# Two score units at a time and K in the small bank: an attention layer with a quantised projection on eight cores

## The chip, the cores and the metric

One Trainium2 chip, eight cores. Each core works on one sample of the batch, with its own copy of the weights, and the cores do not talk to each other. The metric is the device time of the slowest core in microseconds (us). The engines of a core are TensorE (PE in the rows, its weight loads PEld), VectorE (DVE), ScalarE (ACT), GpSimd (POOL) and SyncE (SP), which only issues transfers.

## The reference

Input x is (8, 2048, 1024) in float32. One layer:

```
qkv = x @ W_qkv + b_qkv            # 16 heads of 64
q, k = layernorm(q), layernorm(k)  # over the 64 of a head
scores = q k^T / 8, masked: key after query, or 512 or more rows before it
out = softmax(scores) @ v
x1 = layernorm(x + out @ W_out + b_out)        # over 1024
xq = 8-bit quantisation, row by row, of x1 / rms(x1)
y = layernorm(x1 + xq @ (w_int8 * scale)^T + bias)
```

The window of 512 keys makes attention a band: a block of 512 queries sees the 512 keys of its own group and the 512 before.

## The kernel before, in words

A core's 2048 rows are 16 tiles of 128 rows, in four groups of 512. The 16 heads are eight pairs. The unit of the main loop is a **step** s = 0 to 31: pair c = s mod 8 of group g = s // 8. `LATE` is 29, so the loop at line 482 runs the steps 0 to 28; 29 to 31 and the tail are written out behind it and are not touched.

In a step several things are under way, each at another stage:

- *Attention of pair s.* In the first group it has three units, in the later groups five: `units` (line 46). A unit is 512 score columns for each of the two heads. `scores` (line 415) writes a unit to one of two score buffers `sc` of two banks each; ScalarE takes the exponential into one of four `pT` (`exp_unit`, line 979, line 990); GpSimd multiplies the mask onto its ends (`mask`, line 1175); `pv` (line 433) multiplies it with V into the two banks `ov`. The scores of a head are products over 64 rows of the array, those of the two heads lie in its two halves; all other products use all 128 rows.
- *The end of attention of pair s - 1.* Units 3 and 4 of a pair are multiplied with V in the next step. Then ScalarE makes the reciprocal sums (`denominators`, line 992; `rec`, line 1003) and VectorE scales the output into `qa` (`attn_out`, line 705, line 710). `pv(s, 0)` waits for `attn_out(s - 1)` (semaphore `s_at`, line 438), since it overwrites `ov`.
- *Q and K of chunk n = s + 3.* `z(n, 0)` and `z(n, 1)` (line 327) are the eight products each for Q and K of one pair. Both go to the small bank `d0`; ScalarE evicts each with its bias (`z_evict`, line 970); GpSimd squares (`square`, line 1160); `var` (line 350) sums the squares in bank `d1`; ScalarE takes a logarithm (`ln_var`, line 973) and, for both at once, the exponential that gives the reciprocal deviation (`rstd_qk`, line 1035). In the next step VectorE scales Q (`scale_q`, line 638), makes queries (`queries`, lines 645 and 650) and keys (`keys`, lines 661 and 666).
- *The shift of chunk n - 1.* Softmax is taken against an upper bound of each row instead of its maximum. GpSimd prepares a few keys (`guard_keys`, line 1201), `guard` (line 357) multiplies them into `d1`, VectorE takes the maximum and writes `crep` (`guard_max`, lines 679 and 686), `shift` (line 367) transposes that back into `d1`, and in the next step VectorE adds it to the queries (`shift_queries`, line 692, line 695). That frees `d1`.
- *V.* `v` (line 375) makes one half tile of V in `d0`; VectorE evicts it (`v_evict`, line 697, line 701).
- *One half layer of a tile.* From step 8 on, steps with c = 0 to 3 run the output projection of a tile of the previous group (`proj`, line 391, two halves), those with c = 4 to 7 the quantised product (`ffn`, line 403, two halves), all in `d0`. VectorE adds each half into the row in `xh` (`h_evict`, line 716, line 722; `y_evict`, line 765, line 771) with statistics behind it. One step later (c = 1 to 4) the first norm follows, two steps later (c = 2 to 5) largest value, scales and quantisation (`abs_max` line 741, `quant_scales` lines 748 to 755, `quantise` line 762), and a step after the quantised product the second norm (line 782). GpSimd adds the biases to the rows (`add_bias`, line 1217), that of the second layer once the tile is quantised.

PSUM is full: two score buffers of two banks, two `ov`, and the small banks `d0` and `d1`. What sets the order is the program of each engine, written out by hand: an engine works its queue strictly in order, and semaphores hold it until the other engine has come so far. `take(bank)` (line 322) waits until the last content of a small bank has been read.

In the steps 8 to 28, TensorE's order is scores 0, Q, products with V of units 3 and 4 of the pair before spread behind Q and K, and so on:

```
scores 0 | Q (d0) | pv 3 of s-1 | scores 1 | K (d0) | pv 4 of s-1 | var Q
scores 2 | V (d0) | var K | scores 3 | half layer 0 (d0) | pv 0, 1 | guard
scores 4 | half layer 1 (d0) | pv 2 | shift
```

VectorE's is: `scale_q`, `shift_queries`, `queries`, `keys`, (largest value, scales), `v_evict`, `attn_out`, (second norm, first norm), first addition, `guard_max`, (quantise), second addition. ScalarE takes an `exp`, then evictions and small steps, and so on in turn; GpSimd has mask 0, square of Q, mask 1, square of K, guard's keys, mask 2, mask 3, biases, mask 4.

## Time and profile before

| | |
|---|---|
| time, median of three runs | 567.8 us (567.13 to 569.61) |
| span of the profiled execution, slowest core | 565.7 us (all cores 561.1 to 565.7) |
| TensorE busy | 458.0 us, 81% |
| VectorE busy | 423.9 us, 75% |
| ScalarE busy | 376.3 us, 67% |
| GpSimd busy | 369.1 us, 65% |

The span runs from the first to the last instruction of the core; the time of a run includes what lies around it. An engine's busy share is a mean over stages of different kinds. A row of a timeline says when an instruction (or several alike) started, how long it took, and in brackets how long the engine had been idle and whose end released it. Busy times of products are modelled at their ends, so for those the text goes from start to start.

### The profile page before, as it was taken

What the parts mean: (1) busy time and instruction counts of PE and PEld (TensorE: products, weight loads), DVE (VectorE), ACT (ScalarE), POOL (GpSimd) and SP (SyncE); (2) the same over time, 40 slices, a digit from 0 to 9 for tenths busy, and PEclk for the clock granted to TensorE, in tenths of its full rate; (3) what the DMA queues carried; (4) which work ended last, traced back from release to release, by engine and by line L of the source; (5) the groups of instructions that cost most, each with busy time, mean ns of one, the idle gap of its engine ahead of it and who ended that gap; (6) DMA issues with size and microseconds to landing.
All of it is one profiled execution on the core that took longest, in us unless ns stands there. A gap on an engine that the chain in (4) does not pass through costs nothing.

```text
span 565.7 us, 9811 instructions; the slowest of 8 cores (561.1 to 565.7 us)
## 1 busy us (share of the span) xinstructions
PE 458.0 (81%) x2546; PEld 201.7 (36%) x2546; DVE 423.9 (75%) x693; ACT 376.3 (67%) x542; POOL 369.1 (65%) x422
## 2 busy tenths in 40 slices
PE   0676877878799898889999898989999896697683
PEld 0232333333344343334444343434444342233231
DVE  3579887574656888976777888977768988846894
ACT  1234566774757878766667888867667788573663
POOL 3255779654777778775777777785777877647331
PEclk9899899999999999999999999999999999889999
DMA  8698243994000001432220100031220011132203
GB/s 163 167 212 166 96 112 92 197 184 87 2 1 1 3 19 20 94 94 75 75 76 0 20 20 1 20 102 68 75 75 2 19 20 20 44 125 75 75 0 148
DMA packets 22291, 40.24 MB, mean 71 GB/s; under 512 B 13664, under 2 KB 15968, under 8 KB 20576
## 3 DMA queue, kind: packets, MB, share of 16 engines
q1 hardware_dynamic: 18864, 28.63, 15.5%
q0 software_dynamic: 3376, 11.01, 12.4%
q8 instruction: 23, 0.38, 0.3%
q14 instruction: 28, 0.23, 0.1%
HBM read 39.11 MB, written 8.39 MB: 84 GB/s over the span
## 4 chain that ended last, share of the span: by engine, by line
PE 35%; DVE 23%; issue 19%; ACT 14%; POOL 4%; DMA 3%; DVEq 1%; ACTq 0%; POOLq 0%; SPq 0%
PE d L344 9%; PE d L385 6%; PE ov L449 5%; PE d L410 4%; PE d L398 4%; DVE nrm L661 3%; PE sc L427 2%; ACT zbq L970 2%; ACT zbk L970 2%; ACT rec L1000 2%; ACT rec L998 2%; DVE vt L701 2%; DVE qa L710 2%; DMA xT<-xT 2%; DVE xh L771 1%
## 5 line engine op out<-in xcount | busy, mean ns | idle before, releaser
L1185 POOL TENSOR_TENSOR pT<-pT,cb_s 128x256 bf16<-128x256 bf16 x176 | 152.8, 879 | 62.4 <-ACT pT L990 62.2
L990 ACT ACTIVATE pT<-sc 128x1024 bf16<-128x1024 f32 x136 | 138.2, 1020 | 41.9 <-PE sc L427 41.0
L344 PE MATMUL d<-xT,wqk_s 128*128 128x512 bf16 x464 | 111.2, 383 | 26.9 <-ACT zbq L970 19.9
L449 PE MATMUL ov<-pT,vt 128*128 128x512 bf16 (+1 forms) x448 | 79.4, 300 | 6.4 <-POOL pT L1185 5.0
L344 PEld LDWEIGHTS d<-xT,wqk_s 128*128 128x128 bf16 x464 | 41.5, 98 | 84.3 <-issue 43.7
L1211 POOL TENSOR_SCALAR bd<-kT,hv 128x63 bf16<-128x63 bf16 (+1 forms) x128 | 60.6, 489 | 8.6 <-DVE kT L666 8.6
L385 PE MATMUL d<-wv_s,xT 128*128 128x512 bf16 x224 | 53.3, 381 | 8.6 <-ACT zbk L970 8.6
L449 PEld LDWEIGHTS ov<-pT,vt 128*128 128x128 bf16 x448 | 41.8, 98 | 49.2 <-issue 14.7
L710 DVE TENSOR_TENSOR qa<-ov,rec 64x512 bf16<-64x512 f32 x64 | 43.9, 686 | 19.1 <-ACT rec L1003 18.0
L1164 POOL TENSOR_TENSOR sqq<-zbq 128x512 bf16<-128x512 bf16 x31 | 36.4, 1175 | 32.7 <-ACT zbq L970 32.7
L1218 POOL TENSOR_TENSOR xh<-xh,fb_s 128x1024 f32<-128x1024 f32 x16 | 34.0, 2127 | 34.5 <-DVE q L762 20.2
L427 PE MATMUL sc<-qa,kT 64*128 64x512 bf16 (+1 forms) x448 | 55.6, 304 | 0.9 <-ACT pT L990 0.9
L701 DVE CAST vt<-d 128x512 bf16<-128x512 f32 x28 | 19.4, 692 | 47.7 <-PE d L385 47.6
L977 ACT ACTIVATE lnv<-d,hv 128x512 f32<-128x512 f32 x64 | 43.7, 682 | 16.2 <-PE d L354 16.2
L410 PE MATMUL d<-wf_s,q8T 128*128 128x512 bf16 x192 | 47.9, 394 | 6.7 <-DVE vt L701 4.2
L398 PE MATMUL d<-wo_s,qa 128*128 128x512 bf16 x192 | 45.4, 379 | 6.1 <-DVE vt L701 6.1
L1164 POOL TENSOR_TENSOR sqk<-zbk 128x512 bf16<-128x512 bf16 x31 | 32.2, 1039 | 21.5 <-ACT zbk L970 21.5
L970 ACT ACTIVATE zbk<-d,bqk 128x512 bf16<-128x512 f32 x29 | 19.9, 687 | 37.5 <-PE d L344 21.8
L1218 POOL TENSOR_TENSOR xh<-xh,bo_s 128x1024 f32<-128x1024 f32 x16 | 33.9, 2125 | 11.0 <-DMA xh<-x 11.0
L970 ACT ACTIVATE zbq<-d,bqk 128x512 bf16<-128x512 f32 x29 | 19.8, 682 | 23.5 <-DVE nrm L638 14.4
L1037 ACT ACTIVATE lnv<-lnv 128x1024 f32<-128x1024 f32 x32 | 34.0, 1062 | 1.0
L385 PEld LDWEIGHTS d<-wv_s,xT 128*128 128x128 bf16 x224 | 20.0, 97 | 35.4 <-issue 15.8
(110 smaller groups left out, 759.2 us busy)
## 6 DMA issues: line engine op xcount, KB each, us to landing
xh<-wqk SPq DMA_DIRECT2D x8, 1024.0 KB, 8.0
xh<-x SPq DMA_DIRECT2D x16, 512.0 KB, 3.3
out<-xh SPq DMA_DIRECT2D x16, 512.0 KB, 2.8
xT<-xT POOLq DMA_DIRECT2D x3, 1024.0 KB, 13.0
wv_s<-wv POOLq DMA_DIRECT2D x2, 1024.0 KB, 15.2
wo_s<-wo POOLq DMA_DIRECT2D x1, 2048.0 KB, 24.1
wf_s<-w POOLq DMA_DIRECT2D x1, 2048.0 KB, 19.1
xT<-xT POOLq DMA_DIRECT2D x2, 512.0 KB, 9.8
```

The source lines that it names most:

```text
L344: m = e.matmul(z_bank(n, i), wqk[:, c, k, i * 128:(i + 1) * 128], xT[g % 2][:, k, :], start=(k == 0), stop=(k == 7))
L385: m = e.matmul(v_bank(u), xT[g % 2][:, k, i * 128:(i + 1) * 128], half(wv[:, k], hf), start=(k == 0), stop=(k == 7))
L398: m = e.matmul(d0, qa[g % 2][:, k, i * 128:(i + 1) * 128], half(wo[:, k], hf), start=(k == 0), stop=(k == 7))
L410: m = e.matmul(ffn_bank(t, hf), q8T[t % 2][:, k * 128:(k + 1) * 128], half(wf[:, k], hf), start=(k == 0), stop=(k == 7))
L427: m = e.matmul(sc[k % 2][:, h * 512 + col:h * 512 + col + nq * 128], kT[64 * h:64 * h + 64, c, slot * 128:(slot + 1) * 128], qa[g % 2][64 ...
L449: m = e.matmul(ov[h][:, q0 * 128:(q0 + nq) * 128], vt[:, slot, c, 64 * h:64 * h + 128], pT[k % 4][:, h * 512 + col:h * 512 + col + nq * 12 ...
L970: e.activation(out=z_buffer(n, i), in_=z_bank(n, i), func=AF.Identity, bias=bqk[:, col:col + 1]).then_inc(s_zb, 1)
L990: e.activation(out=pT[k % 4], in_=sc[k % 2], func=AF.Exp).then_inc(s_exp, 1)
L1164: e.tensor_mul(sq[i], z_buffer(n, i), z_buffer(n, i)).then_inc(s_sq, 1)
L1185: return e.tensor_mul(both(t, c0, c1), both(t, c0, c1), mb)
L1211: m = e.tensor_scalar(out=dst[:, i0:i1, :], in0=src[:, at[i0]:at[i0] + i1 - i0, 0:NKEY], scalar1=gkh[h], scalar2=kaph[h], op0=ALU.mult, op ...
L1218: e.tensor_add(xh[t % 4], xh[t % 4], row).then_inc(ready, 1)
```

## The change

From step 8 on (`PAIRED`) the order of the four engines is written anew. TensorE issues scores 0 and 1 back to back, then scores 2 and 3; K's products go to bank `d1` instead of `d0`; `pv` of units 3 and 4 of the pair before both come between Q and K; `pv` of units 0 and 1 come ahead of the first half of `proj` or `ffn` (`project` in the diff); the guard moves behind scores 4. VectorE does `attn_out` ahead of `v_evict`. ScalarE takes the exponentials two at a time, makes the reciprocal sums before K's eviction, and takes `ln_var` of K and `rstd_qk` later. GpSimd masks two units ahead of the square of Q and does the guard's keys ahead of the square of K. No instruction is added or left out.

```diff
+PAIRED = 8
...
+        def z_name(n, i):
+
+            return "d1" if n >= PAIRED + 3 and i == 1 else "d0"
...
-                    take("d0")
+                    take(z_name(n, i))
...
-                    free["d0"] = (s_zb, 2 * n + i + 1)
+                    free[z_name(n, i)] = (s_zb, 2 * n + i + 1)
...
-            for s in range(LATE):
+            def project(s, hf):
+                tp, tf = proj_tile(s), ffn_tile(s)
+                if tp is not None:
+                    proj(tp, hf)
+                if tf is not None:
+                    ffn(tf, hf)
+
+            for s in range(PAIRED):
...
+            for s in range(PAIRED, LATE):
+                n = chunk(s)
+                scores(s, 0)
+                scores(s, 1)
+                z(n, 0)
+                if s == 8:
+                    e.wait_ge(s_cr, s + 2)
+                    shift(s + 1)
+                else:
+                    pv(s - 1, 3)
+                    pv(s - 1, 4)
+                z(n, 1)
+                scores(s, 2)
+                scores(s, 3)
+                for vu in v_units(s):
+                    v(*vu)
+                var(n, 0)
+                pv(s, 0)
+                pv(s, 1)
+                project(s, 0)
+                var(n, 1)
+                scores(s, 4)
+                pv(s, 2)
+                guard(n - 1)
+                project(s, 1)
+                e.wait_ge(s_cr, n)
+                shift(n - 1)
...
+                if 8 < s < LATE:
+                    attn_out(s - 1)
                 for vu in v_units(s):
                     v_evict(*vu)
-                if 8 < s < LATE:
-                    attn_out(s - 1)
...
+                if PAIRED <= s < LATE:
+                    exp_unit(s, 0)
+                    exp_unit(s, 1)
+                    z_evict(n, 0)
+                    denominators(s - 1)
+                    z_evict(n, 1)
+                    if to is not None:
+                        rstd2(to)
+                    if tb is not None:
+                        rstd1(tb)
+                    exp_unit(s, 2)
+                    exp_unit(s, 3)
+                    ln_var(n, 0)
+                    if tc is not None:
+                        quant_scale(tc, s)
+                    if tb is not None:
+                        first_norm(tb)
+                    ln_var(n, 1)
+                    exp_unit(s, 4)
+                    if tb is not None:
+                        rms(tb)
+                    rstd_qk(n)
+                    continue
...
+                if PAIRED <= s < LATE:
+                    mask(s, 0)
+                    mask(s, 1)
+                    square(n, 0)
+                    guard_keys(m1)
+                    square(n, 1)
+                    mask(s, 2)
+                    mask(s, 3)
+                    biases(tx, tg)
+                    mask(s, 4)
+                    continue
```

`biases` holds the two `add_bias` calls with their waits, as they stood in the loop. `tx` and `tg` are the tiles whose rows get the first and the second bias in this step; `tb`, `tc` and `to` those that get the first norm, the quantisation and the second norm.

## Rows read from the trace of the kernel before

**Rows 1.** Busy time by stretch, steps 9 to 16, 17 to 24, 25 to 28; then step 19:

```profile
core 5: us, PE busy (x) PEld busy (x) DVE busy (x) ACT busy (x) POOL busy (x), PEclk, DMA share, GB/s
166.88:291.79 124.91, 113.56 (x658) 50.80 (x656) 100.42 (x166) 94.83 (x137) 92.84 (x105) 1.00 0.18 49
291.79:415.45 123.66, 113.46 (x658) 50.76 (x656) 99.21 (x165) 94.93 (x137) 92.28 (x104) 1.00 0.14 43
415.45:478.06 62.61, 54.88 (x322) 24.37 (x320) 51.17 (x91) 51.18 (x76) 46.35 (x52) 1.00 0.07 17
322.88:338.76 15.88, 14.53 (x86) 6.41 (x84) 13.85 (x25) 12.70 (x19) 12.04 (x14) 1.00 0.11 22
```

**Rows 2.** Waits over the whole span, TensorE: us in total, times, longest.

```profile
PE d L344 <- ACT zbq L970: 19.9, 29, 3.8
```

**Rows 3.** Timeline of TensorE, steps 16 and 17: start, us, instruction.

```profile
284.78 1.89 PE L398 MATMUL d<-wo_s,qa 128*128 128x512 bf16 x8 [0.51 <-DVE vt L701]
286.50 1.03 PE L449 MATMUL ov<-pT,vt 128*128 128x512 bf16 x4
287.37 0.39 PE L362 MATMUL d<-bd,q8s 128*128 128x128 bf16 x4
...
290.32 0.38 PE L370 MATMUL d<-cb_s,crep 128*128 128x128 bf16 x4
...
291.01 1.89 PE L344 MATMUL d<-xT,wqk_s 128*128 128x512 bf16 x8
...
293.89 1.89 PE L344 MATMUL d<-xT,wqk_s 128*128 128x512 bf16 x8 [0.23 <-ACT zbq L970]
...
296.76 1.89 PE L385 MATMUL d<-wv_s,xT 128*128 128x512 bf16 x8
...
299.69 1.89 PE L398 MATMUL d<-wo_s,qa 128*128 128x512 bf16 x8 [0.51 <-DVE vt L701]
```

**Rows 4.** Timeline of VectorE, the same steps.

```profile
287.13 0.69 DVE L722 TENSOR_TENSOR xh<-d,xh 128x512 f32<-128x512 f32 x1
...
289.38 0.69 DVE L686 TENSOR_TENSOR crep<-d,gmax 128x512 bf16<-128x512 f32 x1 [0.17 <-DVE gmax L679]
...
291.79 0.67 DVE L638 TENSOR_TENSOR nrm<-zbq,lnv 128x512 bf16<-128x512 bf16 x1
...
294.68 0.87 DVE L666 TENSOR_SCALAR kT<-nrm 128x512 bf16<-128x512 bf16 x1 [0.17 <-DVE nrm L661]
...
301.75 0.69 DVE L722 TENSOR_TENSOR xh<-d,xh 128x512 f32<-128x512 f32 x1
```

**Rows 5.** Timeline of VectorE, step 19 and the start of step 20.

```profile
322.88 1.19 DVE L638 TENSOR_TENSOR nrm<-zbq,lnv 128x512 bf16<-128x512 bf16 x1
...
327.53 0.50 DVE L666 TENSOR_SCALAR kT<-nrm 128x512 bf16<-128x512 bf16 x1 [0.17 <-DVE nrm L661]
...
329.85 0.21 DVE L755 TENSOR_SCALAR stats<-stats 128x1 f32<-128x1 f32 x1
...
331.34 1.41 DVE L710 TENSOR_TENSOR qa<-ov,rec 64x512 bf16<-64x512 f32 x2 [0.37 <-ACT rec L1003]
...
333.28 0.69 DVE L722 TENSOR_TENSOR xh<-d,xh 128x512 f32<-128x512 f32 x1
...
336.73 0.68 DVE L722 TENSOR_TENSOR xh<-d,xh 128x512 f32<-128x512 f32 x1
...
338.76 0.87 DVE L638 TENSOR_TENSOR nrm<-zbq,lnv 128x512 bf16<-128x512 bf16 x1 [0.24 <-issue]
```

**Rows 6.** Timeline of VectorE, step 28, the attention output of step 27.

```profile
470.91 1.41 DVE L710 TENSOR_TENSOR qa<-ov,rec 64x512 bf16<-64x512 f32 x2 [0.92 <-ACT rec L1003]
```

**Rows 7.** Timeline of TensorE, step 28, the product that waited for it.

```profile
472.68 1.02 PE L449 MATMUL ov<-pT,vt 128*128 128x512 bf16 x4 [1.04 <-DVE qa L710]
```

**Rows 8.** Timeline of TensorE, step 30: two score units back to back.

```profile
492.01 0.61 PE L427 MATMUL sc<-qa,kT 64*128 64x512 bf16 x4
492.55 0.61 PE L449 MATMUL ov<-pT,vt 128*128 128x384 bf16 x4
```

**Rows 9.** Timeline of GpSimd, step 19: masks beside the scale of Q.

```profile
323.48 2.28 POOL L1185 TENSOR_TENSOR pT<-pT,cb_s 128x512 bf16<-128x512 bf16 x2
```

More of the change, by code:

```diff
@@ L249, in half @@
             return ap[:, h * 512:(h + 1) * 512]
+        def z_name(n, i):
+            return "d1" if n >= PAIRED + 3 and i == 1 else "d0"
         def z_bank(n, i):
-            return half(sc[n % 2], i) if n < 3 else d0
+            if n < 3:
+                return half(sc[n % 2], i)
+            return d1 if z_name(n, i) == "d1" else d0
         def z_buffer(n, i):
@@ L1220, in gpsimd_program, with biases @@
             e.memset(vt[:, :, :, 64:128], 1.0)
+            def biases(tx, tg):
+                if tx is not None:
+                    if tx == 0:
+                        e.wait_ge(s_bo, 2)
+                    e.wait_ge(s_xh[tx % 4], 16 * (tx // 4 + 1))
+                    add_bias(tx, bo, s_xb)
+                if tg is not None:
+                    if tg == 0:
+                        e.wait_ge(s_rep, 32)
+                    e.wait_ge(s_q8, tg + 1)
+                    add_bias(tg, fb, s_xf)
             e.dma_start(out=xT[0][:, 0:4], in_=d_xT[0][:, 0:4]).then_inc(s_xT0, 16)
@@ L1267, in gpsimd_program @@
                         mask(s, j)
-                    if j == 3 and tx is not None:
-                        if tx == 0:
-                            e.wait_ge(s_bo, 2)
-                        e.wait_ge(s_xh[tx % 4], 16 * (tx // 4 + 1))
-                        add_bias(tx, bo, s_xb)
-                    if j == 3 and tg is not None:
-                        if tg == 0:
-                            e.wait_ge(s_rep, 32)
-                        e.wait_ge(s_q8, tg + 1)
-                        add_bias(tg, fb, s_xf)
+                    if j == 3:
+                        biases(tx, tg)
             def bias_tail(t):
```

## The prediction

> **What bounds the kernel now.** I read the busy time by stretch first. The steps 9 to 28 that the change rewrites (of 32; step 8 is the first) take 124.91, 123.66 and 62.61 us, at a granted TensorE clock of 1.00 of full speed, the upper of its levels (2.4 GHz) [rows 1]. TensorE is the busiest engine there, 14.2 us of a step's 15.5, but in the one step shown singly VectorE is busy 13.85 of 15.88 us as well: no engine alone makes the length. The waits say what TensorE stands for: 19.9 us over 29 times for the eviction of Q ahead of K's products (line 344) [rows 2]. That is the wait the change goes for. Then I followed one turn of a step in which VectorE has little to do (steps 15, 16, 17 and their like, c = s mod 8 of 7, 0 and 1; I call them light), and one of a step that also quantises a tile (c = 2 to 5; heavy). The two are bound by different chains.
>
> A light step is a ring over both engines [rows 3, 4]. From the first projection (299.69) to its addition into the row (301.75) 2.06 us; from an addition (287.13) to the shift's eviction into `crep` (289.38) 2.25; from there to the shift product (290.32) 0.94; to Q's products (291.01) 0.69; to K's (293.89) 2.88; to V's (296.76) 2.87; to the projection (299.69) 2.93, for V is evicted between (its row says that it waited for line 701). The sum is 14.62, and addition to addition is 301.75 - 287.13 = 14.62: the ring closes without a remainder. Only what shortens a piece of this ring shortens a light step.
>
> A heavy step is VectorE's: scale of Q (322.88), K's keys done at 328.03, quantisation scales done at 330.06, attention output at 331.34, first addition 333.28, second 336.73, next scale 338.76, 15.88 us [rows 5]. Its bf16 pieces are stretched: the scale of Q takes 1.19 us where a light step has 0.67 [rows 4, 5], while GpSimd multiplies masks right beside it [rows 9].
>
> **The change part by part.** The sum is made against the profiled execution, whose span is 565.7 us; the timed runs have a median of 567.8, so 2.1 us lie around the span, and I add them unchanged.
>
> *Scores in pairs.* Five blocks of half-array products become three. Two units back to back take 0.54 us until the next product [rows 8], so the second unit costs about 0.2 where it has a neighbour. The columns stay the same; what goes is the step in and out of a block, some 0.2 us twice a step (an estimate: 4 x 128 columns of the guard take 0.32 around a scores block, while 512 columns inside a row of eight take 1.72/8 = 0.215 [rows 3]).
>
> *K in its own bank.* Q's eviction no longer stands between Q's and K's products. Q to K becomes the eight products, 1.72, and the two products with V that now lie there, 0.87 [rows 3]: 2.59 for 2.88. K to V becomes 1.72 plus a pair, 0.54 + 0.1: 2.36 for 2.87. Shift to Q gains a unit: 0.69 + 0.2 = 0.89. The rest of the ring stays, so 2.06 + 2.25 + 0.94 + 0.89 + 2.59 + 2.36 + 2.93 = 14.02; I take **14.05 us for a light step**. K's bank is also the shift's, and is free once line 695 has read it; that comes right after the scale of Q and, in a light step, just before K's products are due: I cost the wait at nothing, and more of it is in a rival below. The wait for V's eviction stays: its cover, two products with V, is 0.87 long, and an eviction to its follower 0.94, as from `crep` to the shift.
>
> *Products with V ahead of the projection, and `attn_out` ahead of `v_evict`.* This is the part that works the other way. Before, the first projection needs only V's eviction, and VectorE fills its 2 us with `attn_out`: attention output to addition is 333.28 - 331.34 = 1.94 us [rows 5]. After it, TensorE comes to the projection only behind `pv(s,0)` and `pv(s,1)`, and `pv(s,0)` waits for `attn_out(s-1)`. From the start of `attn_out` (470.91) to the product that waited for it (472.68) is 1.77 [rows 6, 7]; then two units, 0.87, and projection to addition, 2.06: 4.70. VectorE has only `v_evict` and the small statistics (in some steps the second norm) to put there, so it idles over a microsecond, and it is the engine that a heavy step hangs on. Heavy step: 5.15 (to the keys) + 2.03 (scales) + 4.70 + 3.45 (between additions) + 1.79 (338.76 - 336.73 less the 0.24 idle) = **17.1 us where 15.88 were**. Two waits of before fall away and are not in this sum: that for V, and that for the reciprocal sums (0.37), which are now made before K's eviction.
>
> *ScalarE's new order* puts the exponential of the reciprocal deviation behind the fifth `exp`, and `ln_var` between the long ones. In both kinds of step the chain (scores 4, `exp`, two small ones, `rstd_qk`) starts where VectorE still has the rest of the first addition, the guard's maximum and the whole second addition ahead of it, 2.25 us and more [rows 4], so I cost it at nothing; with that cover gone, each us that it ends late is a us of the step, since the next scale of Q waits for it. *GpSimd's order* (two masks, then squares, with the guard's keys before K's square): K's square is now due only after the projection, and the guard's keys after two more products; both have the projection's length to spare. The bias for the second layer still waits for the quantised tile, and the last mask behind it; its late products now come before K's, not after. That holds TensorE in heavy steps, beside VectorE's longer chain, and is also costed at nothing. SyncE's and GpSimd's DMAs stay where they are.
>
> *The other steps.* c = 2 has the long chain, but nothing on GpSimd waits for a quantised tile in the step before: 17.1 with 4.25 for 5.15 (between 3.76 and 5.15, nearer the light step), 16.2. c = 3 and 5: 17.1; c = 4, whose scale of Q took 0.87 for 1.19 [rows 5]: 16.9. c = 6 has no scales to make (17.1 - 2.03 = 15.1) and no tile to quantise between its additions, some 0.3 less by estimate: 14.8. Eight steps: 3 x 14.05 + 16.2 + 2 x 17.1 + 16.9 + 14.8 = 124.25, against 123.66 [rows 1]: +0.6. The first group of eight holds a load of x and is longer by it in both: +0.6 again. Steps 25 to 28 (c = 1 to 4): 14.05 + 16.2 + 17.1 + 17.1 = 64.45 against 62.61: +1.8. Step 8 stands between the gain of a light step (0.6) and one more VectorE hand-over (0.94); I take 0. **Sum +3.0: span 568.7, time 570.8 us.** Light steps lose 0.57 (14.62 to 14.05), or up to 0.86 where the second norm stood before the addition (284.78 to 287.13 is 2.35, not 2.06 [rows 3, 4]); the eight steps with c = 3 to 5 gain about 1.2 each. The unseen prices: the bf16 pieces (3.76 to 5.15, the light step from 291.79 to 295.55 and the heavy one [rows 4, 5]) and TensorE's wait for `attn_out`, from 1.77 as seen to nothing if `attn_out` is done long before.
>
> **The rivals.**
>
> *Slower still: the shared access of VectorE and GpSimd spreads to the light steps.* Place: scale of Q to keys. GpSimd now does two masks and a square in a row where it had gaps. If all light steps take 5.15 there, `attn_out` starts 1.4 us later, the projection about 0.35 us later than the ring allows, on seven steps, and K's bank comes free a little late: 3; c = 2 pays 0.7 more, three times: 2. 575.8 us. It decides once a mask or square is under way when `scale_q` starts. For: 1.19 beside 2.28 us of masks [rows 5, 9]. Against: the light row with 0.67.
>
> The Trainium skill says, on its page "SBUF — State Buffer", section "Who interferes with whom", that a VectorE instruction with two SBUF inputs and a GpSimd instruction that reads SBUF exclude each other, and that whichever starts first holds the access for its whole length. By that rule this rival is the rule of every step in which GpSimd has no gap, and the sum would be this rival's. The trace agrees with it in the heavy step and does not show the new order.
>
> *Faster: the pieces shrink in heavy steps.* If the masks, moved, no longer lie beside VectorE's bf16 pieces, the heavy steps c = 3 to 5 lose 1.39 each, eight times: -11, 559.8 us. Against: the bias and the mask behind it hang on the quantised tile, so they follow VectorE's own order.
>
> *Faster: the wait for `attn_out` is hidden.* If VectorE's work before `attn_out` is not what holds heavy steps, they stay as they are and only the light gains are left: nine steps (c = 6 too) at some 0.75, 7: 560.8 us. For: the wait for the reciprocal sums goes. A step of TensorE alone (about 13.6 us, the 14.2 now less the steps in and out) in all 21 would take off 21 x 1.9 = 40 and give 528; VectorE's 13.85 busy in a heavy step [rows 1] exclude it there.
>
> **How the numbers follow.** A measurement of this kernel can tell about 0.5% (2.8 us) from no change. The forecast has 0.55, with its own range 567 to 574.5; it splits into 0.27 no change and 0.28 slower. The slower rival has 0.18, the two faster ones 0.16 and 0.09; 0.02 is left for mixtures that end near no change. So faster 0.25, no change 0.29, slower 0.46. The range 559.5 to 577.5 takes in the faster rivals' main part and the slower one with a margin.
>
> **What would show it.** Right: additions in steps of c = 7, 0 and 1 follow each other at 14.0 to 14.2 us, in heavy ones at 16.8 to 17.2; the first addition (lines 722 and 771 of before) now waits for TensorE by over a microsecond in heavy steps; line 344 no longer waits for Q's eviction; `pv(s,0)` waits for line 710. Wrong: heavy steps under 16 us, or scales of Q at 0.7 us there; light steps at 14.6 or more, or K's products waiting for line 695; a wait of `exp` for a mask's buffer, which I have nowhere.

## The result, and the profile after

The kernel after takes 584.44 us in the median of six runs, where the one before took 568.27. In two of the six (615.94 and 617.55 us) all cores of one die ran at a lower granted clock, and the ratios below leave such runs out. The ratio is then 1.0265, 95% interval 1.0242 to 1.0287; changes from one kernel to another are read from such ratios, 0.001 of which is 0.57 us. The forecast had the sign, with 570.8 us, but the range ended at 577.5. The profiled execution has a span of 580.4 us on its slowest core, 14.7 more than before. Busy time by stretch comes first, for the steps 9 to 16, 17 to 24 and 25 to 28, then for step 19; it answers to [rows 1].

```profile
core 3: us, PE busy (x) PEld busy (x) DVE busy (x) ACT busy (x) POOL busy (x), PEclk, DMA share, GB/s
170.92:300.08 129.16, 114.03 (x657) 49.87 (x655) 102.42 (x165) 94.76 (x137) 92.41 (x105) 0.99 0.18 50
300.08:426.90 126.82, 112.47 (x658) 49.73 (x657) 100.07 (x165) 94.73 (x137) 92.67 (x104) 1.00 0.14 43
426.90:492.71 65.81, 54.24 (x322) 24.09 (x320) 50.10 (x90) 52.06 (x77) 46.34 (x52) 1.00 0.05 10
330.85:348.42 17.57, 14.45 (x86) 6.34 (x84) 13.87 (x26) 13.51 (x20) 11.96 (x14) 1.00 0.10 20
```

No engine has much more to do. Over the first three stretches VectorE is busy 252.6 us where it had 250.8, TensorE 280.7 for 281.9 and ScalarE 241.6 for 240.9, but the stretches are 10.6 us longer. What grew is waiting. From one scale of Q to the next, the 21 rewritten steps come to this (sums in us; the forecast column is the prediction's step lengths, with 1.0 more for the load of x in step 13, as before):

| steps | before | forecast | after |
|---|---|---|---|
| 8 | 15.68 | 15.68 | 19.83 |
| c = 7, 0, 1 (seven light ones) | 105.80 | 98.35 | 101.43 |
| c = 2 (three) | 48.17 | 48.6 | 48.70 |
| c = 3 (three) | 46.99 | 51.3 | 52.27 |
| c = 4 (three) | 46.99 | 50.9 | 51.89 |
| c = 5 (two) | 32.78 | 35.2 | 37.13 |
| c = 6 (two) | 30.45 | 29.6 | 30.37 |
| sum | 326.86 | 329.6 | 341.62 |

So 12.0 us more than forecast, in three places. **First, a light step.** TensorE's timeline, steps 15 and 16 (start, us, instruction, idle time before it and its releaser; rows left out are marked), answers to [rows 3]:

```profile
284.95 1.89 PE L351 MATMUL d<-xT,wqk_s 128*128 128x512 bf16 x8 [0.17 <-issue]
...
287.54 1.89 PE L351 MATMUL d<-xT,wqk_s 128*128 128x512 bf16 x8
289.91 1.90 PE L392 MATMUL d<-wv_s,xT 128*128 128x512 bf16 x8
...
292.86 1.89 PE L405 MATMUL d<-wo_s,qa 128*128 128x512 bf16 x8
294.58 0.38 PE L361 MATMUL d<-sqk,cb_s 128*128 128x512 bf16 x1
294.90 0.39 PE L434 MATMUL sc<-qa,kT 64*128 64x256 bf16 x4
295.22 0.61 PE L456 MATMUL ov<-pT,vt 128*128 128x384 bf16 x4
296.14 0.38 PE L369 MATMUL d<-bd,q8s 128*128 128x128 bf16 x4 [0.31 <-issue]
...
298.43 0.38 PE L377 MATMUL d<-cb_s,crep 128*128 128x128 bf16 x4 [0.17 <-issue]
...
299.46 1.89 PE L351 MATMUL d<-xT,wqk_s 128*128 128x512 bf16 x8
```

VectorE in the same step, then one row each of ScalarE's and of GpSimd's timeline; they answer to [rows 4]:

```profile
286.91 0.78 DVE L687 TENSOR_SCALAR q8s<-nrm,hv 128x512 bf16<-128x512 bf16 x1
287.87 1.20 DVE L692 TENSOR_SCALAR qa<-q8s,cv_s 128x512 bf16<-128x512 bf16 x1 [0.18 <-DVE q8s L687]
...
294.92 0.69 DVE L764 TENSOR_TENSOR xh<-d,xh 128x512 f32<-128x512 f32 x1 [1.23 <-PE d L405]
...
296.63 0.68 DVE L721 TENSOR_REDUCE gmax<-d 128x8 f32<-128x504 f32 x1 [0.21 <-PE d L369]
297.49 0.69 DVE L728 TENSOR_TENSOR crep<-d,gmax 128x512 bf16<-128x512 f32 x1 [0.17 <-DVE gmax L721]
...
295.06 0.69 ACT L1019 ACTIVATE lnv<-d,hv 128x512 f32<-128x512 f32 x1 [1.67 <-PE d L361]
...
287.88 1.04 POOL L1231 TENSOR_TENSOR sqq<-zbq 128x512 bf16<-128x512 bf16 x1 [0.34 <-ACT zbq L1012]
```

The wait for Q's eviction is gone: K's products follow Q's by 2.59 us, as forecast, and nothing holds them. Projection to addition is 2.06, as before. But from the addition to `crep` it is 2.57 us where [rows 4] have 2.25: the guard starts 1.22 after the addition (0.24 before, 287.37 against 287.13), since TensorE comes to it behind K's variance, scores 4 and pv 2, and stands idle for 0.31 right ahead of it. VectorE waits for it. K's variance lies in the guard's bank, and ScalarE's logarithm has read it at 295.75, 0.39 before the guard starts. The same 2.51 to 2.57 stand in 19 of the 21 steps (steps 13 and 24 have 2.74 and 2.68), and the guard starts 0.35 to 0.39 behind the end of that logarithm in 20 (step 24: 0.51). One more piece of the ring is longer than forecast: from the shift to Q's products it is 299.46 - 298.43 = 1.03 here (0.88 to 1.09 in the light steps; forecast 0.89).

**Second, a heavy step.** VectorE in step 19 and TensorE's product in between; they answer to [rows 5] and [rows 7]:

```profile
337.96 1.40 DVE L752 TENSOR_TENSOR qa<-ov,rec 64x512 bf16<-64x512 f32 x2
...
342.64 0.69 DVE L764 TENSOR_TENSOR xh<-d,xh 128x512 f32<-128x512 f32 x1 [2.13 <-PE d L405]
```

```profile
339.72 1.02 PE L456 MATMUL ov<-pT,vt 128*128 128x512 bf16 x4 [1.60 <-DVE qa L752]
340.58 1.89 PE L405 MATMUL d<-wo_s,qa 128*128 128x512 bf16 x8
```

Attention output to addition is 342.64 - 337.96 = 4.68 us (forecast 4.70, before 1.94), and VectorE idles 2.13 of it. TensorE has a new wait in the steps of c = 3 to 6, 0.74 to 0.81 us for the last mask of the pair before, ahead of K's products. The prediction costed it at nothing, and it costs nothing: the attention output starts 7.11 us into step 19 (forecast 7.18).

**Third, steps 8 and 13.** TensorE's timeline in step 8, on the slowest core (3) and on core 0:

```profile
155.60 3.57 PE L351 MATMUL d<-xT,wqk_s 128*128 128x512 bf16 x8 [3.26 <-DVE qa L737]
```

```profile
155.83 1.89 PE L351 MATMUL d<-xT,wqk_s 128*128 128x512 bf16 x8 [3.26 <-DVE qa L737]
```

K's products wait 3.26 us for the addition of the shift, line 737, which frees bank `d1`. That addition comes right behind the scale of Q only from step 9 on (`if s > 8`); in step 8 it still stands behind queries and keys. And then the same eight products take 3.57 us on core 3 and 1.89 on core 0: the granted clock. The whole step takes 17.04 us on the three cores that kept the clock (0, 6 and 7) and 19.83 on core 3, so that of the 4.15 us lost there 1.36 are the wait and 2.79 the clock. Step 13 takes 18.22 us on the three cores that kept it (0, 2 and 6) and 19.90 on core 3. Step 13 on core 3, and the clock of both stretches on cores 0 and 3:

```profile
245.67 1.02 PE L456 MATMUL ov<-pT,vt 128*128 128x512 bf16 x4 [2.26 <-DVE qa L752]
246.53 3.35 PE L417 MATMUL d<-wf_s,q8T 128*128 128x512 bf16 x8
```

```profile
core 0: us, PE busy (x) PEld busy (x) DVE busy (x) ACT busy (x) POOL busy (x), PEclk, DMA share, GB/s
156.00:163.00 7.00, 6.95 (x37) 2.85 (x36) 1.66 (x3) 3.20 (x4) 5.33 (x8) 1.00 0.00 0
245.00:252.00 7.00, 6.25 (x40) 2.66 (x38) 5.47 (x10) 4.17 (x5) 1.99 (x1) 1.00 0.12 24
...
core 3: us, PE busy (x) PEld busy (x) DVE busy (x) ACT busy (x) POOL busy (x), PEclk, DMA share, GB/s
156.00:163.00 7.00, 7.00 (x27) 2.53 (x26) 1.00 (x3) 2.56 (x4) 3.64 (x6) 0.61 0.00 0
245.00:252.00 7.00, 6.05 (x27) 2.38 (x28) 4.33 (x6) 2.83 (x4) 2.34 (x3) 0.76 0.03 5
```

The clock was granted at 1.00, its upper level of 2.4 GHz, on core 0; on core 3 the two stretches have 0.61 and 0.76 in the mean, so part of each ran at the lower level of 1.2 GHz.

### The profile page after: what moved, and what is told of

Read it like the earlier page. It is cut to its first block, busy times and chain, and to the rows that moved or that the text cites. A ratio compares the mean times of both kernels' runs of the same rounds, so it can differ in the third digit from the quotient of the medians.

```text
span 580.4 us, 9811 instructions; the slowest of 8 cores (575.9 to 580.4 us)
## 1 busy us (share of the span) xinstructions
PE 459.8 (79%) x2546; PEld 199.7 (34%) x2546; DVE 425.2 (73%) x693; ACT 376.3 (65%) x542; POOL 369.1 (64%) x422
## 3 DMA queue, kind: packets, MB, share of 16 engines
q1 hardware_dynamic: 18864, 28.63, 15.1%
## 4 chain that ended last, share of the span: by engine, by line
PE 44%; DVE 22%; issue 18%; ACT 6%; POOL 5%; DMA 4%; DVEq 1%; ACTq 0%; POOLq 0%; SPq 0%
PE d L351 9%; PE ov L456 9%; PE d L405 6%; PE d L417 5%; PE d L392 5%; PE sc L434 4%; DVE stats L783 3%; DVE nrm L703 3%; DVE qa L752 2%; PE d L369 2%; PE d L361 2%; DMA xT<-xT 2%; POOL pT L1252 2%; DVE gmax L721 2%; POOL xh L1285 1%
## 5 line engine op out<-in xcount | busy, mean ns | idle before, releaser
L1032 ACT ACTIVATE pT<-sc 128x1024 bf16<-128x1024 f32 x136 | 133.9, 1020 | 47.5 <-PE sc L434 47.4
L351 PE MATMUL d<-xT,wqk_s 128*128 128x512 bf16 x464 | 112.8, 387 | 20.1 <-ACT zbq L1012 12.4
L456 PE MATMUL ov<-pT,vt 128*128 128x512 bf16 (+1 forms) x448 | 77.9, 300 | 33.6 <-DVE qa L752 19.9
L351 PEld LDWEIGHTS d<-xT,wqk_s 128*128 128x128 bf16 x464 | 43.2, 99 | 76.7 <-issue 36.5
L456 PEld LDWEIGHTS ov<-pT,vt 128*128 128x128 bf16 x448 | 38.4, 97 | 73.1 <-issue 49.7
L752 DVE TENSOR_TENSOR qa<-ov,rec 64x512 bf16<-64x512 f32 x64 | 43.9, 685 | 15.3 <-ACT rec L1045 13.9
L1231 POOL TENSOR_TENSOR sqq<-zbq 128x512 bf16<-128x512 bf16 x31 | 38.0, 1224 | 25.1 <-ACT zbq L1012 24.8
L434 PE MATMUL sc<-qa,kT 64*128 64x512 bf16 (+1 forms) x448 | 48.5, 304 | 0.5 <-ACT pT L1032 0.5
L764 DVE TENSOR_TENSOR xh<-d,xh 128x512 f32<-128x512 f32 x24 | 16.5, 689 | 24.4 <-PE d L405 22.1
L1040 ACT ACTIVATE rec<-ov 64x512 f32<-64x512 f32 x32 | 19.0, 594 | 19.7 <-PE ov L456 19.5
L813 DVE SCALAR_TENSOR_TENSOR xh<-d,stats,xh 128x512 f32<-128x512 f32 x24 | 17.9, 748 | 17.3 <-PE d L417 17.2
```

What stands on the lines that cost most here:

```text
L351: m = e.matmul(z_bank(n, i), wqk[:, c, k, i * 128:(i + 1) * 128], xT[g % 2][:, k, :], start=(k == 0), stop=(k == 7))
L434: m = e.matmul(sc[k % 2][:, h * 512 + col:h * 512 + col + nq * 128], kT[64 * h:64 * h + 64, c, slot * 128:(slot + 1) * 128], qa[g % 2][64 ...
L456: m = e.matmul(ov[h][:, q0 * 128:(q0 + nq) * 128], vt[:, slot, c, 64 * h:64 * h + 128], pT[k % 4][:, h * 512 + col:h * 512 + col + nq * 12 ...
L752: m = e.tensor_mul(qa[g % 2][r, c, :], ov[h][r, :], rec[r, :])
L1032: e.activation(out=pT[k % 4], in_=sc[k % 2], func=AF.Exp).then_inc(s_exp, 1)
L1231: e.tensor_mul(sq[i], z_buffer(n, i), z_buffer(n, i)).then_inc(s_sq, 1)
```

## The experiments

All but those that say otherwise start from the kernel after. Each length is that of the run's slowest core. Lines left out of an edit are marked by three dots.

**1. Step 8 in the old order.**

```diff
-PAIRED = 8
+PAIRED = 9
```

> The paired order begins at step 9 instead of 8. Theory (step 8 loses 4 us, because K's products wait 3.26 us in their new bank for the late addition of the shift, and on some cores the clock then falls): step 8 goes back from 19.8 to about 15.7 us and the time to about 580.3 us. Rival (step 8 only takes early what step 9 would wait for anyway): step 9 becomes longer and the time stays above 583 us.

Measured: 580.81 us, ratio to before 1.0229 (1.02 to 1.0258). Step 8 is back at 15.69 us. Against the kernel after that is 2.0 us less (1.0265 to 1.0229) and not 4.15, since step 28 of that core took 20.24 us where the kernel after has 17.64. Its timeline, then that of step 28 after:

```profile
479.14 1.86 PE L456 MATMUL ov<-pT,vt 128*128 128x512 bf16 x4 [2.83 <-DVE qa L752]
480.80 3.62 PE L417 MATMUL d<-wf_s,q8T 128*128 128x512 bf16 x8
```

```profile
484.28 1.02 PE L456 MATMUL ov<-pT,vt 128*128 128x512 bf16 x4 [2.84 <-DVE qa L752]
485.14 1.89 PE L417 MATMUL d<-wf_s,q8T 128*128 128x512 bf16 x8
```

The wait is the same to 0.01 us; behind it the same eight products take 3.62 us in one kernel and 1.89 in the other. So the clock may or may not fall behind one and the same wait. It does so within one execution too: in the kernel after, step 28 takes 20.08, 20.15 and 19.33 us on cores 1, 2 and 7 and 17.64 or 17.65 on the other five.

**2. The shift first, in step 8 too.**

```diff
-                if s > 8 and m2 is not None:
+                if s >= 8 and m2 is not None:
                     shift_queries(m2)
...
-                if s <= 8 and m2 is not None:
+                if s < 8 and m2 is not None:
                     shift_queries(m2)
```

> The kernel after, with one edit: in step 8 too VectorE adds the shift ahead of queries and keys, as it does from step 9 on. Theory (the 4.15 us of step 8 come from K's products waiting in d1 for that addition, which the code moves ahead only from step 9 on): the wait of 3.26 us before K's products goes to under 0.6, step 8 takes 15.7 to 16.7 us where it took 19.83, the granted clock there stays at 1.00, and the time is 579.5 to 582 us. Rival (the wait only moves: step 8's products with V or its attention output of step 7 come late in any case): step 8 takes 18 us or more, 582.5 to 585 us.

Measured: 578.68 us, ratio 1.0192 (1.0171 to 1.0212), less than either theory had. Step 8 takes 14.73 us, shorter than before (15.68): done right, the change gains in this step what it gains in a light one.

```profile
155.82 1.89 PE L351 MATMUL d<-xT,wqk_s 128*128 128x512 bf16 x8 [0.94 <-DVE qa L737]
```

The wait is 0.94 us for 3.26, longer than the 0.6 I expected, and what follows makes up for it. This one place in the order costs 4.1 us of the time (1.0265 to 1.0192). The core timed here is another one, which kept the clock in step 13 and lost it in step 28 (19.33 us). Where no clock is lost, the place is worth 2.3 us of step 8 (17.04 to 14.73).

**3. Work in the waits.** Q's products in step 8 and V's in step 13 are made twice (the second pass writes over the first), which puts 1.7 us of products into each wait.

```diff
-                for k in range(8):
+                for k in list(range(8)) * (2 if n == 11 and i == 0 else 1):
...
-                for k in range(8):
+                for k in list(range(8)) * (2 if u == 17 else 1):
```

> Sixteen products more: Q's eight in step 8 and V's eight in step 13 are done twice, which leaves the result as it is and makes the idle time of TensorE ahead of the two slow stretches 1.7 us shorter. Theory (an idle TensorE of 2 to 3 us lets the granted clock fall, on some cores): K's eight products of step 8 take 1.9 us on every core instead of up to 3.6, the first half of the second layer in step 13 1.9 instead of up to 3.4, and the slowest core gets 2 to 4 us faster: 580.5 to 582.5 us. Rival (the clock falls for another reason, such as the load of x in step 13 or a fixed moment): the slow stretches stay and the time is 584 to 588 us.

Measured: 580.95 us, ratio 1.0228 (1.0202 to 1.0254). Step 8 takes 16.41 us for 19.83, step 13 18.22 for 19.90, and the granted clock is 1.00 in both on all eight cores. Step 13:

```profile
239.18 3.63 PE L392 MATMUL d<-wv_s,xT 128*128 128x512 bf16 x16
242.64 0.38 PE L361 MATMUL d<-sqq,cb_s 128*128 128x512 bf16 x1
243.56 1.02 PE L456 MATMUL ov<-pT,vt 128*128 128x512 bf16 x4 [0.54 <-DVE qa L752]
244.42 1.89 PE L417 MATMUL d<-wf_s,q8T 128*128 128x512 bf16 x8
```

More products, and a shorter time: in step 13 the clock alone cost 1.68 us, for the wait of `pv` on `attn_out` still ends when VectorE says; 18.22 is also what the cores of the kernel after took that kept the clock. The two steps gain 5.1 us and the time only 2.1 (1.0265 to 1.0228), for in step 28, which has no fill, the clock now fell on all eight cores: 19.00 to 20.38 us, 19.33 on the slowest core, where the kernel after has 17.65.

**4. The order of `attn_out` undone.** `attn_out` behind V's eviction again, and the products with V behind the projection.

```diff
-                pv(s, 0)
-                pv(s, 1)
                 project(s, 0)
+                pv(s, 0)
+                pv(s, 1)
                 var(n, 1)
...
```

> Only the two edits on the attention output are undone: products with V of units 0 and 1 behind the projection again, V's eviction ahead of the attention output again. Theory (that order costs heavy steps their 1.3 us, but the late variance of K holds the guard, and would hold it more if the products come between): heavy steps get back a few tenths only, light ones lose up to 0.9 us, since the guard moves behind two more products: 583 to 589 us. Rival (the attention order is all that heavy steps lose by): heavy steps fall to 15.6 us, 572 to 576 us in all.

Measured: 585.83 us, ratio 1.0294 (1.0253 to 1.0334). The additions come early again, in steps of c = 3 10.2 to 10.3 us into the step for 11.8 to 12.0, but `crep` only at 13.9 to 14.1 (14.3 to 14.5): VectorE now waits 1.40 us for the guard, since K's variance stands still further behind the projection. Heavy steps of c = 3 to 5 are 16.5 to 17.2 (step 13: 17.41), light ones 15.2 to 15.5. The 1.5 us move on to the next wait. What that wait is for, ScalarE's and TensorE's rows of step 10 say:

```profile
198.03 0.67 ACT L1019 ACTIVATE lnv<-d,hv 128x512 f32<-128x512 f32 x1
...
199.05 0.38 PE L369 MATMUL d<-bd,q8s 128*128 128x128 bf16 x4 [0.62 <-ACT lnv L1019]
```

In all 21 steps the guard starts 0.35 to 0.39 us behind the end of K's logarithm, as in the kernel after, while the product ahead of it ended 0.27 to 0.93 us before. So what holds it is its bank, which K's variance fills until that logarithm has read it.

**5. K's variance early.** Beside edit 4, K's variance straight behind Q's and ahead of the projection, its logarithm straight behind that of Q, its square ahead of the guard's keys, and the guard ahead of scores 4.

```diff
                 var(n, 0)
-                pv(s, 0)
-                pv(s, 1)
-                project(s, 0)
                 var(n, 1)
+                project(s, 0)
+                pv(s, 0)
+                pv(s, 1)
+                guard(n - 1)
                 scores(s, 4)
-                pv(s, 2)
-                guard(n - 1)
                 project(s, 1)
+                pv(s, 2)
...
```

> Pairs, K's bank and the early products of units 3 and 4 stay. The attention output goes behind V's eviction and the products of units 0 and 1 behind the projection; K's square, variance and logarithm come early, and the guard ahead of scores 4. Step 8 is as in the change. Theory (attention output ahead of the projection plus the late variance make the heavy steps long): heavy steps 15.2 to 15.9 us instead of 17.2, light ones 14.0 to 14.4, no slow stretch in step 13: 565 to 569 us. Rival (heavy steps are long because VectorE's bf16 pieces meet GpSimd's masks): heavy steps stay above 16.8 us, 578 us or more.

Measured: 580.02 us, ratio 1.0205 (1.0184 to 1.0226): missed by 11. Addition to `crep` is 2.24 to 2.30 us, so the guard is in time, but both variances share bank `d1`: K's waits there until ScalarE has taken the logarithm of Q's, which stands behind two exponentials (1.62 us of TensorE's time in step 17), and the projection behind it comes 1 us late. Light steps are 15.1 to 15.5, and step 8, left as in the change, takes 18.73.

**6. The mixed order.** Step 8 in the old order; on TensorE var Q, projection 0, var K, pv 0 and 1, guard, scores 4, projection 1, pv 2; on VectorE V's eviction ahead of `attn_out`; on ScalarE the logarithm of Q between exponentials 2 and 3, that of K behind the quantisation's scale.

```diff
                 var(n, 0)
-                pv(s, 0)
-                pv(s, 1)
                 project(s, 0)
                 var(n, 1)
+                pv(s, 0)
+                pv(s, 1)
+                guard(n - 1)
                 scores(s, 4)
-                pv(s, 2)
-                guard(n - 1)
                 project(s, 1)
+                pv(s, 2)
...
                     exp_unit(s, 2)
-                    exp_unit(s, 3)
                     ln_var(n, 0)
+                    exp_unit(s, 3)
...
```

> A version meant to beat both kernels. Kept: scores in pairs, K in the small bank d1, products of units 3 and 4 between Q and K, from step 9 on. Changed: the projection's first half straight behind V and Q's variance, then K's variance, the products of units 0 and 1 and the guard; V's eviction ahead of the attention output; ScalarE takes K's logarithm behind the tile's rounding and ahead of the first norm, Q's between the third and fourth exponential. Theory (heavy steps hang on the attention output ahead of the projection and on the late variance of K, light ones on the ring): light steps 14.0 to 14.5 us, heavy ones (c = 3 to 5) 15.2 to 15.8, addition to crep 2.25 to 2.5: 555 to 561 us. Rival (pairs and K's bank themselves cost the time, or VectorE's pieces meet GpSimd's): heavy steps above 16.5 us, 575 us or more.

Measured: 564.21 us, ratio 0.9939 (0.9921 to 0.9958): faster than both kernels, by 0.6% only against the one before, and 3 us short of what I expected. Heavy steps of c = 3 to 5 take 15.4 to 16.2 us (step 13: 17.26), those of c = 2 14.8 to 15.0, and on no core has one of them a clock under 1.00; but light steps take 14.8 to 15.2, for TensorE waits 0.83 us for V's eviction ahead of the projection (0.51 before, [rows 3]). The guard, now ahead of scores 4 and pv 2, still starts 0.36 us behind K's logarithm in 19 of the 20 steps from 9 on (0.45 in the other), and addition to `crep` is 2.5 to 2.7 in most heavy steps: moving it forward gains nothing while K's variance stays late.

**7. Fill in the other steps.** Edit 1, V's products twice in step 13, K's twice in step 28.

```diff
+                for k in list(range(8)) * (2 if n == 31 and i == 1 else 1):
...
```

> The change from step 9 on, with V's products done twice in step 13 and K's in step 28, so that TensorE idles less ahead of the stretches that were slow in the change and in the run with step 8 undone. The result stays as it is. Theory (the falls of the clock follow those gaps): no stretch with a granted clock under 0.9 in the steps 9 to 28 on any core, step 13 at 18.2 us and step 28 at 17.6 us on the slowest one: 576.5 to 579 us. What is left above 568 is then the order alone. Rival: the clock falls elsewhere and the time stays at 580.5 us or more.

Measured: 578.95 us, ratio 1.0193 (1.018 to 1.0207). In step 13 all cores kept the clock at 1.00; in step 28 the fill ended before the wait for `attn_out` (1.34 us left of it on the slowest core), the clock fell there all the same, and the step took 19.33 us. Of the six cores with 1.34 us left it fell on two, of the two with 2.27 on both. So work ahead of a wait does not always hold the clock.

**8. K back in bank `d0`**, all else as after.

```diff
-            return "d1" if n >= PAIRED + 3 and i == 1 else "d0"
+            return "d0"
```

> The change with K's products back in d0, all else as in the change (step 8 too). Theory (light steps are a ring in which K and then V wait for d0): in light steps K waits some 0.3 us for Q's eviction and V about 0.8 us for K's, which now stands behind the reciprocal sums; they become about 1 us longer, heavy steps stay, step 8 gets back what K's bank cost there (3 us): 585 to 591 us. Rival (K's bank changes nothing in steps 9 to 28): 580 to 582 us by step 8 alone.

Measured: 586.88 us, ratio 1.032 (1.0303 to 1.0337). Light steps take 15.1 to 15.5 us where they had 14.3 to 14.7, heavy ones what they had (17.56 and 16.96 in steps 19 and 20); step 8, in which K no longer waits for the shift, takes 15.05. In the new order, where K's eviction stands behind the reciprocal sums, K's own bank is worth some 0.8 us in each light step and nothing in a heavy one; in the old order it was not tried.

**9. The products with V ahead of the projection, alone.** From the kernel before: only `attn_out` ahead of V's eviction, and pv 0 and 1 ahead of the projection from step 8 on.

```diff
+                    if s >= 8 and j == 3:
+                        for p, u in pv_units(s, j):
+                            pv(p, u)
                     if j >= 3 and tp is not None:
                         proj(tp, j - 3)
...
```

> The kernel before with one part of the change alone: products with V of units 0 and 1 ahead of the projection's first half, attention output ahead of V's eviction, from step 8 on. Theory (the projection then hangs on the attention output, which in the old order comes late, behind K's eviction and two logarithms): attention output to addition becomes 4.7 us in place of 1.9 in every step, 2 to 2.8 us a step: 605 to 630 us. Rival (this order is harmless): 566 to 571 us.

Measured, in one run: 630.67 us. The attention output starts where it did (8.46 us into step 19) and the addition follows 4.7 us later where the clock held, as expected, and 6.1 to 6.4 where it fell, as it did in many steps. Step 11, for one, takes 18.3 us on the five cores that kept the clock, 20.0 on the other three, and 15.55 in the kernel before. In the change, with the reciprocal sums ahead of K's eviction, `attn_out` comes at 4.3 us of a light step and not at 7.6; by the two traces that saves the light steps most of this price, though it was not tried alone.

**10. K's variance early, alone.** Edit 1, and with `attn_out` left as in the change: var Q, pv 0, var K, pv 1, projection 0, guard, scores 4; the two logarithms and K's square come forward to match.

```diff
                 var(n, 0)
                 pv(s, 0)
+                var(n, 1)
                 pv(s, 1)
                 project(s, 0)
-                var(n, 1)
+                guard(n - 1)
                 scores(s, 4)
-                pv(s, 2)
-                guard(n - 1)
                 project(s, 1)
+                pv(s, 2)
...
```

> The kernel after, with step 8 in the old order (as in the first experiment, 580.8 us) and with K's variance made before the first projection: TensorE's order is var Q, pv 0, var K, pv 1, projection 0, guard, scores 4, projection 1, pv 2; on ScalarE the logarithm of Q stands between exponentials 2 and 3, that of K behind the quantisation's scale; GpSimd squares K ahead of the guard's keys. attn_out stays ahead of V's eviction and pv 0 and 1 ahead of the projection. Theory (a late variance of K holds the guard by 0.28 us in nearly every step): addition to crep is 2.25 to 2.3 where it was 2.53, light steps 14.0 to 14.2, heavy steps 16.8 to 17.1, and the time 574 to 577 us. Rival (the order of attn_out alone makes the length, and the guard's wait only stands beside it): addition to crep falls but the next scale of Q waits for its reciprocal deviation instead, steps as before, 579.5 to 582.

Measured: 582.25 and 586.15 us, both far over the 574 to 577 of the theory and too far apart for more, so the steps of the profile (of the second) must say the rest. Addition to `crep` is 2.24 to 2.30 us, as expected; but light steps take 14.8 to 14.9 (step 25: 15.33), heavy ones of c = 3 to 5 17.0 to 17.5 where the clock held. TensorE and VectorE, step 17:

```profile
307.42 0.38 PE L361 MATMUL d<-sqk,cb_s 128*128 128x512 bf16 x1 [0.60 <-ACT lnv L1019]
307.63 0.59 PE L456 MATMUL ov<-pT,vt 128*128 128x512 bf16 x2
308.06 1.89 PE L405 MATMUL d<-wo_s,qa 128*128 128x512 bf16 x8
```

```profile
310.13 0.69 DVE L764 TENSOR_TENSOR xh<-d,xh 128x512 f32<-128x512 f32 x1 [2.74 <-PE d L405]
...
312.37 0.69 DVE L728 TENSOR_TENSOR crep<-d,gmax 128x512 bf16<-128x512 f32 x1 [0.17 <-DVE gmax L721]
```

What the guard gains (0.3) the projection loses: it starts 8.16 us into step 17 and not 7.30, in part since var K waits 0.60 for the logarithm of Q. My theory had only the one end of it.

**11. Two orders by kind of step, first try.** Light steps as in edit 10, heavy ones as in edit 6 (but on GpSimd K's square stands ahead of the guard's keys in both).

```diff
+                if s % 8 in (0, 1, 6, 7):
+                    pv(s, 0)
+                    var(n, 1)
+                    pv(s, 1)
+                    project(s, 0)
+                    guard(n - 1)
+                else:
+                    project(s, 0)
+                    var(n, 1)
...
```

> The kernel of the last experiment in the steps with c = 6, 7, 0 and 1 (attn_out ahead of V's eviction, products with V and K's variance ahead of the projection), and in the steps with c = 2 to 5 the mixed order that ran in 564.2 us (V's eviction first, the projection straight behind the variance of Q). Theory (a light step has time for attn_out before V is there, a heavy one has not, so that each kind of step wants its own order): light steps 14.0 to 14.3 where the mixed order had 14.8, heavy steps 15.4 to 16.2, and the time 556 to 560 us. Rival (the gain of a light step comes from what the step before it leaves, and goes when the orders alternate): light steps stay at 14.7 and more, 563 to 566 us.

Measured: 564.75 us, ratio 0.9949 (0.993 to 0.9969). Light steps are 14.8 to 15.2, those of edit 10. The time is the rival's; the cause need not be, since edit 10 has the same light steps without alternating orders.

**12. Two orders, second try.** In light steps (and c = 6) all engines have exactly the order of the change, in heavy ones that of edit 6, but for GpSimd, which squares K ahead of the guard's keys there.

```diff
+                if s % 8 in (0, 1, 6, 7):
+                    pv(s, 0)
+                    pv(s, 1)
+                    project(s, 0)
+                    var(n, 1)
+                    scores(s, 4)
+                    pv(s, 2)
+                    guard(n - 1)
...
```

> Step 8 in the old order; in the steps with c = 6, 7, 0 and 1 all four engines have exactly the order of the kernel after (with K's variance behind the projection); in the steps with c = 2 to 5 all have the mixed order that ran in 564.2 us (V's eviction first, projection straight behind the variance of Q, then variance of K, products with V, guard). Theory (each kind of step wants its own order, and what failed in the kernel that alternated before was only that K's variance stood ahead of the light steps' projection): light steps 14.35 to 14.8 as in the kernel after, heavy steps 15.0 to 16.2 as in the mixed order, and against the mixed order nine light steps gain some 0.4 us each, 559.5 to 562 us. Rival (the two orders hand over badly: a step that follows one of the other order waits for what that left late): 563 to 566 us.

Measured: 559.84 us, ratio to the kernel before 0.9839 (0.9822 to 0.9856), the fastest of all. Its stretches of the same steps, and TensorE in step 20:

```profile
170.25:292.30 122.05, 111.60 (x658) 49.79 (x657) 101.55 (x165) 95.47 (x137) 93.26 (x105) 1.00 0.19 53
292.30:413.18 120.88, 111.51 (x658) 49.73 (x656) 100.07 (x166) 95.55 (x138) 92.69 (x104) 1.00 0.15 45
413.18:473.79 60.61, 53.64 (x322) 24.05 (x319) 50.47 (x90) 51.78 (x76) 45.99 (x52) 1.00 0.06 12
```

```profile
344.19 0.38 PE L361 MATMUL d<-sqq,cb_s 128*128 128x512 bf16 x1
345.40 1.89 PE L417 MATMUL d<-wf_s,q8T 128*128 128x512 bf16 x8 [0.83 <-DVE vt L753]
347.12 0.38 PE L361 MATMUL d<-sqk,cb_s 128*128 128x512 bf16 x1
347.34 1.03 PE L456 MATMUL ov<-pT,vt 128*128 128x512 bf16 x4
348.73 0.38 PE L369 MATMUL d<-bd,q8s 128*128 128x128 bf16 x4 [0.36 <-ACT lnv L1032]
```

Light steps are 14.4 to 14.7 us as after, heavy ones of c = 3 to 5 15.4 to 16.0 as in edit 6 (step 13: 17.16). In heavy steps TensorE waits 0.83 to 1.44 us for V's eviction and mostly 0.36 to 0.45 for K's logarithm ahead of the guard, and no longer 1.6 to 2.8 for `attn_out` (0.82 in step 28 alone). The three stretches together are 303.54 us where [rows 1] have 311.18.

## Why the prediction was right in sign and short in size

**Right.** The heavy chain: attention output to addition 4.68 us (forecast 4.70), steps of c = 3 and 4 at 16.96 to 17.64 (16.9 to 17.1). VectorE waits for TensorE ahead of the addition, `pv(s,0)` waits for `attn_out`, and Q's eviction no longer holds K's products, all as written. Edits 4 and 6 together show that this order is the price: edit 4, which undoes only it, brings the additions back by 1.6 us but leaves the guard late; edit 6, which moves K's variance as well, has the heavy steps back at 15.4 to 16.2. The ring of the light step holds too but for two pieces: Q to K 2.59 (2.59), K to V 289.91 - 287.54 = 2.37 (2.36), V to projection 2.95 (2.93), projection to addition 2.06, `crep` to shift 0.94. Experiment 8 bears out that K's bank shortens light steps and not heavy ones.

**Wrong, by three terms that were costed at nothing.**

- "Step 8 ... I take 0." It cost 4.15 us on the slowest core, 1.36 of them the wait for the shift and 2.79 the clock that fell behind it. The sentence on K's bank, "that comes right after the scale of Q", is true from step 9 on; I read line 692's place for the loop as a whole and did not follow the one step in which it stands elsewhere. Experiments 1 and 2 show it, and that the step could have gained 0.95.
- The guard. In the ring, "from there to `crep` 2.25" was kept as a piece that "stays". The change puts K's variance behind the projection, the guard waits for the bank that this variance fills, and the piece became 2.51 to 2.57: 0.28 us in each of 19 steps beside 8 and 13, 5.3 us. With the shift to Q at 1.03 for 0.89 it is why light steps are 14.3 to 14.7 and not 14.05, and heavy ones of c = 3 and 4 0.3 over the forecast; those of c = 2 came out at the forecast in spite of it. Edits 5 and 10 bring the piece back to 2.24 to 2.30 when guard and variance move forward together; edit 6, in which the guard stands ahead of scores 4 but K's variance behind the projection, does not. The guard's own place costs nothing: right behind pv 2 it would start at 295.67 in step 16 (an estimate: 0.16 before the modelled end of that product, as in all steps of the kernel before), and VectorE comes to it only at 296.41.
- No term for the granted clock: I took 1.00 as given [rows 1]. Step 13 lost 1.68 us to it (experiment 3) and step 8 2.79 of its 4.15, 4.5 us of the missing 12.0. With 0.28 x 19 = 5.3, 4.15 for step 8 and 1.8 for step 13 over its forecast, 11.3 of the 12.0 are named. The kernel's other runs at 583.81 to 584.99 us lie 1.8 to 3.0 over the profiled one (582.04). That in them the slowest core lost the clock in step 28 too is likely, as three cores did in the profiled one, but their steps are not on record.

Two smaller slips. The ring was read in step 16: from addition to addition 14.62 us stand before only behind c = 0, and 15.03 behind c = 7, so that 14.05 for all light steps is 1.06 less than the 15.11 they took in the mean, more than the 0.57 to 0.86 that the prediction names; they gained 0.62. And in the sum for steps 25 to 28 the step with c = 4 stands at 17.1 and not at the 16.9 given for it, 0.2 too much.

**The rivals.** The slower one, shared access, came in part: in the light step queries take 0.78 and 1.20 us where similar pieces took 0.41 and 0.35 before, and the keys end 4.41 us into the step and not 3.76. It costs nothing, since VectorE idles 1.23 us ahead of the addition. The Trainium skill ("SBUF — State Buffer", section "Who interferes with whom") says that a VectorE instruction of a kind that needs the access it shares with GpSimd excludes GpSimd's while it holds it, and the other way round, and that the first to issue holds it for its whole length. The trace fits in one respect, the 1.20 us from 287.87 ending 0.15 behind the square that GpSimd ran from 287.88 to 288.92; which of the two was first, starts 0.01 us apart can't say. In heavy steps nothing moved (keys at 5.15 and 5.16), which also refutes the faster rival of shrunken pieces. The other faster rival, a hidden `attn_out`, is refuted for heavy steps by 2.13 us of idle VectorE; in light steps `pv(s,0)` did not wait for it.

## What to carry to other kernels

A reorder that takes one wait off TensorE pays only where TensorE's ring sets the step; where VectorE sets it, whatever makes VectorE's next work wait for TensorE is the price, and the two kinds of step may want two orders (559.84 us against 564.21 with the mixed one and 584.44 with that of the change). When a buffer moves to another bank, list for every step, the first and the last of the loop above all, who frees that bank and where that stands in its engine's queue. And a ring's pieces are only kept if nothing that they wait for moves: here K's variance, whose logarithm frees the guard's bank, needed a line of its own.

## What the runs showed of the hardware

After waits of TensorE of 2.26 to 3.26 us the granted clock fell on some cores and not on others, in the same execution and behind the same wait: behind 3.26 us in step 8 the eight products of K took 1.89 us on cores 0, 6 and 7 and 2.34 to 3.57 on the other five; in step 13, behind 2.26, the first half layer took 1.89 on cores 0, 2 and 6 and 2.92 to 3.44 on the others; in step 28, behind 2.84, it fell on three cores there, and on all eight in experiment 3 behind the same wait. On core 3 the falls cost 2.79 us in step 8 and 1.68 in step 13. Where 1.7 us of products filled the waits of steps 8 and 13 it fell on none (experiment 3); in step 28 it fell on four cores in spite of such a fill (experiment 7). What decides on which core it falls stays open. For a kernel timed by its slowest core, one core is enough.
